# Bias row's high part on ScalarE, and weight splits one step later, in the opening of an attention and expert layer

## What was changed

The high part of the value bias is made by one ScalarE copy of 1 x 1024 instead of two VectorE copies of 1 x 512; VectorE subtracts in two halves as before, the first half now behind the low part of Wv's first half. The split of Wv's second half, and the copy of the small rows out of PSUM with the centroids, move from ahead of step 0 into step 0. The splits of Wq's and Wk's second halves move from step 0 to step 1, and that of the output weights from step 1 to step 2. The clearing of `seen` moves up.

```diff
--- before.py
+++ after.py
@@ -229,6 +229,7 @@
         wq_split = sem("wq_split")
         wk_split = sem("wk_split")
         wv_split = sem("wv_split")
+        bv_hi_ready = sem("bv_hi_ready")
         bv_split = sem("bv_split")
         wout_split = sem("wout_split")
         pool_step = sem("pool_step")
@@ -532,15 +533,14 @@
             act.wait_ge(small_turned, 1)
             act.copy(small[:, 0:2 * C], ps_ctx[:, 0, 0:2 * C]).then_inc(small_ready, 1)
             high_weights(2, 0)
+            act.wait_ge(bv_cleared, 1)
+            act.wait_ge(bv_loaded, 16)
+            act.copy(bv_parts[0:1, :], bv_row[:]).then_inc(bv_hi_ready, 1)
             act.wait_ge(small_ready, 1)
             tanh_qk(0)
             act.wait_ge(consts_ready, 2)
             for m in value_units(-1):
                 tanh_v(m)
-            high_weights(2, 1)
-            act.wait_ge(small_turned, 2)
-            act.copy(small[:, 2 * C:SMALL], ps_ctx[:, 1, 2 * C:SMALL]).then_inc(small_ready, 1)
-            act.wait_ge(small_ready, 2)
 
             for k in range(GROUPS):
                 i, s = k % 8, k // 8
@@ -549,7 +549,12 @@
                 exp_scores(k)
                 if k + 1 < GROUPS:
                     tanh_qk(k + 1)
-                if k == 1:
+                if k == 0:
+                    high_weights(2, 1)
+                    act.wait_ge(small_turned, 2)
+                    act.copy(small[:, 2 * C:SMALL], ps_ctx[:, 1, 2 * C:SMALL]).then_inc(small_ready, 1)
+                    act.wait_ge(small_ready, 2)
+                if k == 2:
                     act.wait_ge(wout_loaded, 16)
                     act.copy(w_hi[3][:], stage[:, 3 * HD:4 * HD]).then_inc(wout_hi_ready, 1)
                 if k == GROUPS - 1:
@@ -563,7 +568,7 @@
                 for m in value_units(k):
                     if m < GROUPS:
                         tanh_v(m)
-                if k == 0:
+                if k == 1:
                     high_weights(0, 1)
                     high_weights(1, 1)
             high_ctx(GROUPS - 2)
@@ -639,7 +644,6 @@
             def split_bv(h):
 
                 cols = slice(h * HALF, (h + 1) * HALF)
-                link(dve.tensor_copy(bv_parts[0:1, cols], bv_row[:, cols]))
                 dve.tensor_tensor(bv_parts[32:33, cols], bv_row[:, cols], bv_parts[0:1, cols],
                                   ALU.subtract).then_inc(bv_split, 1)
 
@@ -823,17 +827,13 @@
             split_first_xT()
             low_weights(0, 0)
             low_weights(1, 0)
-            dve.wait_ge(bv_cleared, 1)
-            dve.wait_ge(bv_loaded, 16)
+            low_weights(2, 0)
+            dve.wait_ge(bv_hi_ready, 1)
             split_bv(0)
-            low_weights(2, 0)
+            dve.memset(seen[:], 0.0).then_inc(seen_ready, 1)
             for m in value_units(-1):
                 split_v(m)
             split_bv(1)
-            low_weights(2, 1)
-            dve.wait_ge(small_ready, 2)
-            dve.tensor_copy(cenT[:], small[:, CEN:CEN + E])
-            dve.memset(seen[:], 0.0).then_inc(seen_ready, 1)
             def drain_beside(k):
 
                 for kind, b, h in slots_of.get(k, ()):
@@ -864,9 +864,13 @@
                     if m < GROUPS:
                         split_v(m)
                 if k == 0:
+                    low_weights(2, 1)
+                    dve.wait_ge(small_ready, 2)
+                    dve.tensor_copy(cenT[:], small[:, CEN:CEN + E])
+                if k == 1:
                     low_weights(0, 1)
                     low_weights(1, 1)
-                if k == 1:
+                if k == 2:
                     dve.wait_ge(wout_hi_ready, 1)
                     dve.tensor_tensor(w_lo[3][:], stage[:, 3 * HD:4 * HD], w_hi[3][:], ALU.subtract).then_inc(wout_split, 1)
                 if s >= 1 and i == 4:
```

## The computation

```python
q, k, v = (heads(tanh(x @ W + b)) for W, b in ((Wq, bq), (Wk, bk), (Wv, bv)))   # 128 -> 1024
alpha = softmax(where(causal, q @ k.T / sqrt(64), min))                          # per head, 256 x 256
x = layernorm(x + tanh((alpha @ v) @ Wo + bo))
aff = x @ centroids.T
e = argmax(aff);  g = sigmoid(aff[e])                                            # per token
ye = x + relu(layernorm(x, ln_g[e], ln_b[e]) @ w1[e].T + b1[e]) @ w2[e].T + b2[e]
x = layernorm(x + g * ye + (1 - g) * x)
```

## Baseline

| | before |
|---|---|
| time, median of 3 runs | 305.65 us (305.32 to 306.34) |
| profiled execution, its own time | 305.14 us |
| span of the profiled execution | 303.0 us |
| TensorE busy (matmul) | 276.5 us, 91% |
| VectorE busy | 227.2 us, 75% |
| ScalarE busy | 228.3 us, 75% |
| GpSimd busy | 105.7 us, 35% |
| chain that ended last, by engine | PE 72%, DVE 12%, ACT 7%, issue 4% |

### Profiler output for the unedited kernel

One profiled execution on the slowest core, in us unless ns is written; L12 is line 12 of the kernel. 1 busy time (PEld: TensorE's weight loads), 2 busy tenths in 40 slices (PEclk: granted clock), 3 DMA queues, 4 the chain that ended last, 5 costly groups with the idle time before them and its releaser, 6 DMA issues.

```text
span 303.0 us, 7423 instructions
## 1 busy us (share of the span) xinstructions
PE 276.5 (91%) x2808; PEld 232.1 (77%) x2808; DVE 227.2 (75%) x575; ACT 228.3 (75%) x429; POOL 105.7 (35%) x140
## 2 busy tenths in 40 slices
PE   7989899999999999999999999998797849999970
PEld 7658678787887788788778888886686649999960
DVE  1789976776678997868899786689886615979880
ACT  4499787878888788888878888986865419888860
POOL 6033211312432421454342145424207500546552
PEclk9999999999999999999999999999999979999996
DMA  6769999980000000000000000000001064666510
GB/s 192 229 173 346 313 272 273 275 195 2 2 1 2 2 0 3 11 10 11 11 0 2 2 10 11 11 9 2 1 2 38 28 193 143 204 206 208 185 32 1
DMA packets 31719, 27.37 MB, mean 90 GB/s; under 512 B 1771, under 2 KB 25270, under 8 KB 31684
## 3 DMA queue, kind: packets, MB, share of 16 engines
q1 hardware_dynamic: 29828, 24.48, 29.2%
q0 software_dynamic: 1248, 2.14, 2.2%
q10 hardware_dynamic: 608, 0.28, 0.4%
HBM read 9.46 MB, written 11.78 MB: 70 GB/s over the span
## 4 chain that ended last, share of the span: by engine, by line
PE 72%; DVE 12%; ACT 7%; issue 4%; POOL 2%; DMA 1%; POOLq 0%; DVEq 0%; ACTq 0%
PE ps_work L1001 8%; PE ps_scores L1055 7%; PE ps_scores L1254 7%; PE ps_work L1002 6%; PE ps_work L1003 6%; PE ps_scores L1049 5%; PE ps_work L996 4%; PE ps_ctx L1084 4%; PE ps_ctx L1086 3%; PE ps_ctx L1085 3%; PE ps_scores L1265 3%; PE ps_proj L1265 3%; DVE p_lo L678 3%; PE ps_work L1037 2%; PE ps_proj L1001 2%
## 5 line engine op out<-in xcount | busy, mean ns | idle before, releaser
L417 POOL TENSOR_SCALAR_AFFINE_SELECT probs<-probs 128x512 f32<-128x512 f32 x64 | 46.7, 751 | 131.9 <-ACT probs L496 131.8
L496 ACT ACTIVATE probs<-ps_scores,log_factor 128x1024 f32<-128x1024 f32 x64 | 54.2, 899 | 15.6 <-PE ps_scores L1049 15.4
L678 DVE TENSOR_TENSOR p_lo<-probs,p_hi 128x1024 f16<-128x1024 f32 x64 | 58.7, 959 | 3.6 <-ACT p_hi L503 3.6
L503 ACT CAST p_hi<-probs 128x1024 f16<-128x1024 f32 x64 | 50.2, 837 | 0.2 <-POOL probs L417 0.2
L1055 PE MATMUL ps_scores<-w2T 64*128 64x256 f32 x256 | 50.2, 390 | 0.0
L1049 PEld LDWEIGHTS ps_scores<-w2T 64*128 64x128 f32 x256 | 35.6, 187 | 13.1 <-issue 11.6
L1084 PEld LDWEIGHTS ps_ctx<-v_hi,p_hi 128*128 128x128 f16 x384 | 34.7, 98 | 12.1 <-issue 8.4
L481 ACT ACTIVATE w2T<-ps_work,small 128x512 f32<-128x512 f32 x64 | 40.7, 693 | 2.5 <-PE ps_work L1003 2.4
L1049 PE MATMUL ps_scores<-w2T 64*128 64x128 f32 x256 | 42.0, 285 | 0.0
L1084 PE MATMUL ps_ctx<-v_hi,p_hi 128*128 128x65 f16 x384 | 38.4, 195 | 3.2 <-DVE p_lo L678 1.7
L1085 PE MATMUL ps_ctx<-v_lo,p_hi 128*128 128x64 f16 x384 | 38.2, 193 | 0.0
(11 more groups left out here) (185 smaller groups left out, 643.3 us busy)
## 6 DMA issues: line engine op xcount, KB each, us to landing
slots<-fill SPq DMA_DIRECT2D x4, 2244.0 KB, 21.1
w1n<-wb SPq DMA_DIRECT2D x23, 259.0 KB
w2n<-in_L_ffn_w_dram SPq DMA_DIRECT2D x1, 2048.0 KB, 15.1
w2n<-slots SPq DMA_DIRECT2D x19, 66.0 KB, 2.3
x_all<-in_L_attn_states_dram SPq DMA_DIRECT2D x1, 768.0 KB, 8.2
wb<-in_L_attn_Wq_dram SPq DMA_DIRECT2D x2, 256.0 KB, 3.8
wb<-in_L_attn_Wk_dram SPq DMA_DIRECT2D x2, 256.0 KB, 4.2
wb<-in_L_attn_Wv_dram SPq DMA_DIRECT2D x2, 256.0 KB, 4.4
```

Of the source, the lines that this page charges most:

```text
L417: pool.affine_select(out=v, in_=v, compare_op=ALU.is_ge, fill=0.0, base=0, pattern=[[0, 4], [1, P]], channel_multiplier=-1).then_inc(probs ...
L496: act.activation(probs[:, g % 2, cols], ps[:, cols], ACT.Exp, scale=DH ** -0.5, bias=log_factor[:]).then_inc(exp_done, 1)
L503: act.copy(p_hi[:, g % 2, cols], probs[:, g % 2, cols]).then_inc(p_hi_ready, 1)
L678: dve.tensor_tensor(p_lo[:, g % 2, cols], probs[:, g % 2, cols], p_hi[:, g % 2, cols], ALU.subtract).then_inc(probs_ready, 1)
```

## On the chip

New time over old: 1.008, so slower.

The kernel after the change took 308.43 us (median of 6, 307.93 to 309.36) and the kernel before 305.92 us beside it (6 runs, 305.32 to 306.36): the ratio is 1.008 with a 95% interval of 1.0063 to 1.0096, so the change costs 1.9 to 2.9 us. Forecast were 306.0 us in a range up to 306.9.

What follows compares the result with a forecast made beforehand. ScalarE and VectorE were taken to set the order in the opening, TensorE alone the chain afterwards. Terms -0.41 + 0.72 + 0.1, about +0.4 us on 305.65 us, gave 306.0 us, range 305.2 to 306.9.

Steps and rivals of the forecast that it cites:

- The bias row's high half on ScalarE starts the first value projection 0.41 us sooner: Opening: ScalarE, idle there, takes over VectorE's bias cast that delayed the first value projection; start about 0.41 us sooner.
- The moved rounding and small copy push the first rounding of the probabilities by 0.3 us: Step 0, ScalarE: moved work now precedes the probabilities' first rounding; -0.41 + 0.51 + 0.21, about +0.3 us.
- The splits of the values and the first context product move by the same 0.3 us: Behind the probabilities' first rounding: value splits and first context product wait for ScalarE's order, so also about +0.3 us.
- The two query and key halves in step 1 cost 0.1 to 0.2 us more than the output weights: Step 1, VectorE, on the chain: these halves replace the output weights (1.21 us); 0.1 to 0.2 us more.
- The opening as a whole costs 0.4 us: Sum over the opening: -0.41 + 0.72 + 0.1, about +0.4 us on 305.65 us.
- TensorE carries the opening's shift unchanged to the end: Behind the opening TensorE alone is the chain, so the sum of about +0.4 us reaches the kernel's end.

Runs made afterwards that it cites:

- A pure delay of 0.69 us: Kernel before, with the bias product ahead of value unit 10 in step 6 made three more times, delaying TensorE's stream; 307.01 us against 305.98 (ratio 1.0032).

## Afterwards

### Why the prediction was wrong

**The main cause of the measured loss is that VectorE's instruction list became three instructions shorter.** An 8 KB packet of the instruction queue, which had come at 237.5 us in a quiet stretch, now came at 245.4 us, in the middle of the experts' first loads. The first row load then took 3.42 us instead of 2.23, while TensorE stood waiting for it. Such a load lands in sixteen parts and counts as landed with the last. In both kernels the first part landed 2.08 us after the issue; before the change all sixteen had landed after 2.23 us, after it fifteen had landed after 2.25 us and a single one came after 3.42 us. With three instructions that only wait put back into VectorE's list, and nothing else changed, the packet returned to 239.2 us, the load took 2.26 us, and the kernel took 306.93 us instead of 308.43 (ratios to the kernel before 1.0037 and 1.008). That is 1.3 us by the ratios (0.6 to 2.0 with both intervals) and 1.5 us by the medians, about half of the loss of 2.5 us. The load itself gained 1.16 us.

The Trainium skill, "Runtime: NRT & Kernel Launch", section "Instruction fetch mechanics", says that a sequencer drives its own DMA queue to fetch its next page while it executes the current one, and calls the cost of crossing a block boundary "mostly hidden". The trace agrees with the first: the packets stand on a queue of their own and move with the list's length. The second did not hold for this kernel as a whole: where the packet fell beside a load on the chain, it went with 1.2 us.

Point by point. Where a time is counted from the first block, that is the first transposed block of the input, which reached VectorE 0.16 us sooner in the profiled execution after the change:

- *The bias row's high half on ScalarE starts the first value projection 0.41 us sooner.* Right: counted from the first block it started at 4.11 instead of 4.51 us. With the bias row's part alone the stream of TensorE was 0.41 us sooner at step 6.
- *The moved rounding and small copy push the first rounding of the probabilities by 0.3 us.* Right: 0.13 us by the span's time, 0.29 us from the first block.
- *The splits of the values and the first context product move by the same 0.3 us.* Too small. GpSimd's mask of step 1 started 0.89 us sooner (21.25 against 22.14), and VectorE's second pair of value splits ran beside it: 0.86 and 1.00 us instead of 0.42 and 0.69. The first reciprocal, which waits for the context product, moved by 0.67 us from the first block. That the slowing comes from the mask is read from the overlap; no run took the mask away.
- *The two query and key halves in step 1 cost 0.1 to 0.2 us more than the output weights.* Too small where they stand: they took 1.72 us, and the output weights, now in step 2, 1.21 us as before. The third reciprocal came at 38.38 us against 36.92, the fourth at 43.72 against 43.23, and at step 6 0.64 us from the first block was left. What took up the rest between them was not tested.
- *The opening as a whole costs 0.4 us.* Nearly right, partly because the misses above were taken up again: 0.48 us by the span's time at step 6, 0.64 from the first block. Alone, the bias row's part gave -0.41 and the moves +1.11.
- *TensorE carries the opening's shift unchanged to the end.* This is the step that failed. The forecast summed work on the engines and put all that lies behind the opening at nothing. But the instruction stream is fetched by DMA, at a place that depends on how many instructions stand ahead: that alone was worth about 1.3 us. The granted clock in the tail is not fixed either. The +0.4 us became +2.5.

The rest is the clock's, as far as the traces show it. With the instructions put back the kernel is 1.07 us slower than before (0.6 to 1.7), and the opening explains 0.64 us of that at step 6, or 0.83 us at 231 us. In the profiled execution of the change the granted clock stood at half (1.2 GHz) from 234.6 to 238.0 us, behind a wait of TensorE of 1.83 us. The 28 weight transposes took 4.78 us instead of 3.58, ScalarE's exponential for the gates, which stands behind the copies of their first results, started at 237.51 instead of 236.01 us, and the last scatter, which waits for it, came 1.47 us late where TensorE's stream at 231 us had been 0.63 us late. So the half clock cost 0.84 us there. With the moved splits alone the same difference was 0.82 us, and with the change and the instructions put back 0.80 us, both with transposes at half clock. With TensorE kept busy in that wait the transposes took 3.58 us, the difference was 0.01 us, and the median was 0.95 us lower. An execution of the kernel before with only two waits added to ScalarE's list had the half clock too, but from 0.9 us behind the start of the transposes (4.92 us), and its scatter was on time. A pure delay of 0.69 us cost 1.03 us (0.5 to 1.5).

In how many executions the half clock meets the transposes from their start was not recorded, so its share of the 2.5 us in the median stays open. The mean granted clock was 0.965 to 0.971 in the six executions of the change, 0.970 to 0.986 in those of the kernel before, and 0.964 to 0.981 with the three instructions put back; a part of what these three gave back may therefore have come through the clock. The half clock at the experts' start also lasted longer in the change, until 255.1 us instead of 249.8. It lasted as long in two other kernels with the slow load and no half clock at 236 us, and in three with the half clock at 236 us and a load of 2.2 us; in the two with neither it was half as long. So the slow load is one of two things that went with it.

The Trainium skill, "TensorE: Matmul & The Clock Gate", section "What's actually happening", says that what decides on the clock runs freely and does not start anew with a kernel. The trace agrees as far as it goes: TensorE's wait of 1.84 us ended in the same place of two kernels with the same TensorE list, and only one of the two executions shows the half clock behind it.

### What to carry to other kernels

Before a change that adds or removes instructions is credited or blamed, look at the instruction queue's packets in the DMA view around every load that the chain waits for, and compare their times between the two traces. If such a packet sits in an exposed load, fill the engine's list with waits that are already met, or take some away, and time again: here three of them were worth 1.3 us, three times the gain that the bias row's move had to offer. And work moved to "idle time" is judged by what stands next in that engine's order: ScalarE's place behind the first value units, where the weights' rounding stood before, was free (ScalarE still waited 0.48 us behind it), the place in front of the probabilities was not. The same holds for a result that others wait for, when it stands behind copies of less urgent work, as the exponential for the gates did here.

### What the runs showed of the hardware

- One packet of 8 KB on the instruction queue, taking 0.38 us in a quiet stretch (237.54 us, before) and 0.70 us among the loads (245.44 us, after), went with a delay of 1.0 to 1.2 us of one of the sixteen parts of the first 66 KB row load (3.42, 3.31 and 3.21 us to the last part, against 2.21 to 2.26); the other fifteen were on time. It was seen in every one of the three profiled kernels with 769 instructions in VectorE's list and in none of the five with 772. Why a packet of 0.7 us goes with a part late by more than that was not found.
- The packet moved by about 6 us (from 239.2 to 245.4 us on the same opening) for three instructions. Why it moved so far, between instructions of VectorE that lie much closer together, was not found.
- TensorE's granted clock fell behind a wait of 1.84 us in one execution (transposes 4.92 us) and did not in another (3.58 us) of kernels whose TensorE lists are the same.
- The same kernel took 305.3 us in the median of 14 executions with a mean granted clock of 0.98 or more, and 306.3 us in 21 with 0.972 or less.
